# First graph layer: neighbour sum before the weight product, adjacency columns through slots

### What is the reference?

```python
def L0(x, adj, W, b):
    deg = adj.sum(axis=1)
    dis = (deg + 1e-8) ** (-0.5)
    a_norm = dis[:, None] * adj * dis[None, :]
    h = a_norm @ x
    return h @ W.T + b

x = _layernorm(x + L0(x, adj, L0_gnn_W, L0_gnn_b))
x = _layernorm(x + L1(x, adj, ...))   # masked attention of x with itself
x = _layernorm(x + L2(x, adj, adj, ...))
x = _layernorm(x + L3(x, adj, ...))
```

### Which lines change?

The order of the first layer's two products is exchanged: x is scaled by `dis` and split at once, adj times that is summed in transposed form (features on partitions, 512 nodes as streamed columns, with the later layers' `tile_product`), the sums are copied and split, and multiplied by a split W0. Pairs of row tiles are walked row by row over all four chunks, and at the end chunks 0 and 1 are finished first; the transposed adjacency passes through 13 slots instead of staying. All 16 degrees come from natural rows, through 4 slots. The weights of the second layer are loaded and split earlier, partly on ScalarE, and the order of its jobs changes.

```diff
+SLOTS0 = 13
+NATS = 4
-        order = [(q, c) for n in range(NC - 1) for q, c in
-                 [(q, n) for q in range(n)] + [(n, c) for c in range(n + 1)]]
-        order += [(NU - 1, c) for c in range(NC - 1)] + [(q, NC - 1) for q in range(NU)]
-        pairs0 = [(UJ * q + 2 * i, c) for q, c in order for i in range(UJ // 2)]
+        NP = NT // 2
+        pairs0 = [(m, c) for m in range(NP - 2) for c in range(NC)]
+        pairs0 += [(NP - 2, 0), (NP - 2, 1), (NP - 1, 0), (NP - 1, 1)]
+        pairs0 += [(m, c) for c in range(2, NC) for m in (NP - 2, NP - 1)]
...
+            def load_pair(n):
+                m, c = pairs0[n]
+                if n >= SLOTS0:
+                    sp.wait_ge(done0, n - SLOTS0 + 1)
+                sp.dma_start(A[:, n % SLOTS0, :, :], adj_halves[m, :, :, c * CW:c * CW + CW])\
+                    .then_inc(pair_loaded[n % SLOTS0], 16)
...
+            load_natural(0)
+            load_natural(1)
+            load_x(0)
+            load_pair(0)
             sp.dma_start(asa[:, :], T["a_sa"][0, :].rearrange("(k p) -> p k", p=P),
                          allow_slow_non_contiguous=True).then_inc(gw_loaded, 16)
             sp.dma_start(WsaT, weight("W_saT")).then_inc(gw_loaded, 16)
...
+            for m in range(1, NP - 3):
+                load_pair(4 * m)
+                load_pair(4 * m + 1)
+                load_natural(2 * m + 2)
+                load_pair(4 * m + 2)
+                load_natural(2 * m + 3)
+                load_x(m + 1)
+                load_pair(4 * m + 3)
...
             def product(n):
-                t, c = pairs0[n]
+                m, c = pairs0[n]
                 pe.wait_ge(low0, n + 1)
                 for r in range(2):
-                    pe.wait_ge(features0, t + r + 1)
-                    for i in range(TC):
-                        cols = slice(i * P, i * P + P)
-                        mh = MH[:, n % PAIRS0, r, cols]
-                        ml = AL[c][:, t + r, cols]
-                        for k, (m, u) in enumerate(((mh, UH), (mh, UL), (ml, UH))):
-                            last = pe.matmul(PS[:, 2 * c + i // 2, (i % 2) * D:(i % 2) * D + D],
-                                             m, u[:, t + r, :],
...
+                    pe.wait_ge(features0, 2 * m + r + 1)
+                    last = tile_product(pe, 2 * m + r, MH[:, n % PAIRS0, r, :], ML0[:, n % SLOTS0, r, :], 2 * c)
                 last.then_inc(done0, 1)
+            def rows(c):
+                TH, TL = turned_sums(c)
+                pe.wait_ge(low_a0, DK * (c + 1))
+                for j in range(TC):
+                    last = small_product(pe, PS[:, 2 * c + j // 2, (j % 2) * D:(j % 2) * D + D],
+                                         TH, TL, W0H, W0L, j)
+                    if j % 2:
+                        last.then_inc(rows_out0, 1)
...
+            product(0)
+            attention_vectors()
+            product(1)
+            product(2)
+            pe.wait_ge(gw_made, 1)
+            for n in range(3, last_pair[1] + 2):
                 product(n)
...
+            pe.wait_ge(w0_split, 1)
+            rows(0)
+            product(last_pair[2])
+            rows(1)
+            product(last_pair[3] - 1)
+            product(last_pair[3])
+            rows(2)
+            prepare_job(pe, 0)
+            prepare_job(pe, 1)
+            rows(3)
+            prepare_job(pe, 2)
+            prepare_job(pe, 3)
+            pe.wait_ge(rows_read0, 3 * TC)
+            prepare_job(pe, 4)
+            prepare_job(pe, 5)
...
+            for m in range(1, NP - 2):
+                split_pair(m)
+                low(4 * m)
+                low(4 * m + 1)
+                low(4 * m + 2)
+                sum_natural(2 * m + 3)
+                natural_pair(m + 1)
+                low(4 * m + 3)
...
+            low(n + 5)
+            low_sums(0)
+            low(n + 6)
+            low_sums(1)
+            low(n + 7)
+            take_rows(0)
+            row_variances(0)
+            low_sums(2)
+            take_rows(1)
+            normalise_rows(0)
+            row_variances(1)
+            low_sums(3)
+            normalise_rows(1)
+            job_low(v, 0)
+            job_low(v, 1)
+            take_rows(2)
+            row_variances(2)
+            job_low(v, 2)
+            job_low(v, 3)
+            take_rows(3)
+            normalise_rows(2)
+            row_variances(3)
+            job_low(v, 4)
+            job_low(v, 5)
+            normalise_rows(3)
...
-        for kind, some in (("turn", early), ("edge", early), ("turn", last), ("support", early),
-                           ("edge", last), ("support", last)):
+        for kind, some in (("turn", (0, 1)), ("edge", (0,)), ("turn", (2,)), ("edge", (1,)), ("turn", (3,)),
+                           ("edge", (2,)), ("support", (0, 1, 2)), ("edge", (3,)), ("support", (3,))):
```

More of the change, by code:

```diff
@@ L114, in graph_kernel @@
         with ExitStack() as lay:
-            XW = sb(lay, "XW", [P, NT, D])
-            AL0 = sb(lay, "AL0", [P, NT, CW], F32R)
+            sb(lay, "below_T0", [P, NT, D])
+            T0 = sb(lay, "T0", [P, NT, CW], F32R)
         UL = sb(ctx, "UL", [P, NT, D], F32R)
@@ L215, in graph_kernel @@
         with ExitStack() as lay:
-            AL = [AL0] + [sb(lay, f"AL{c}", [P, NT, CW], F32R) for c in range(1, NC)]
+            sb(lay, "below_ML0", [P, 10 * D + 4 * N])
+            ML0 = sb(lay, "ML0", [P, SLOTS0, 2, CW], F32R)
         with ExitStack() as lay:
-            A = [ring] + [sb(lay, f"A{c}", [P, NT, CW]) for c in range(1, NC)]
+            sb(lay, "below_rows", [P, 10 * D])
+            natural = sb(lay, "natural", [P, NATS, N])
+            A = sb(lay, "A", [P, SLOTS0, 2, CW])
@@ L238, in graph_kernel @@
[L238 to L247, removed]
@@ L248, in graph_kernel @@
-        xt_out, xt_copied = sem("xt_out"), sem("xt_copied")
-        xw_out, xw_copied = sem("xw_out"), sem("xw_copied")
+        W0T, WsaT = (ring[:, i, :].rearrange("p (k d) -> p k d", k=DK) for i in (10, 11))
+        avec = GW[:, 2:4, :].rearrange("p a d -> p (a d)")
+        NP = NT // 2
+        pairs0 = [(m, c) for m in range(NP - 2) for c in range(NC)]
+        pairs0 += [(NP - 2, 0), (NP - 2, 1), (NP - 1, 0), (NP - 1, 1)]
+        pairs0 += [(m, c) for c in range(2, NC) for m in (NP - 2, NP - 1)]
@@ new lines, in graph_kernel @@
+        last_pair = {c: max(n for n, p in enumerate(pairs0) if p[1] == c) for c in range(NC)}
+        x_loaded = [sem(f"x_loaded{m}") for m in range(NP)]
+        pair_loaded = [sem(f"pair_loaded{i}") for i in range(SLOTS0)]
+        nat_loaded = [sem(f"nat_loaded{i}") for i in range(NATS)]
+        nat_summed = [sem(f"nat_summed{i}") for i in range(NATS)]
+        w0_loaded, w0_high, w0_split = sem("w0_loaded"), sem("w0_high"), sem("w0_split")
+        b0_loaded, gates_loaded = sem("b0_loaded"), sem("gates_loaded")
@@ L250, in graph_kernel @@
+        w1_loaded, w1_high, w1_split = sem("w1_loaded"), sem("w1_high"), sem("w1_split")
+        deg_read, dis_ready = sem("deg_read"), sem("dis_ready")
         scaled_high, features0, bias_added0 = sem("scaled_high"), sem("features_0"), sem("bias_added_0")
         high0, low0, done0 = sem("high_0"), sem("low_0"), sem("done_0")
+        copied_a0, low_a0, rows_out0 = sem("copied_a0"), sem("low_a0"), sem("rows_out_0")
         rows_read0 = sem("rows_read_0")
         var0, roots0 = sem("var_0"), sem("roots_0")
-        def transpose_bank(c, k):
-            return (0, 2, 2, 6)[c] + k
@@ L259, in xw_bank, with turned_sums @@
[L259 to L276, removed]
+        def turned_sums(c):
+            at = NT - 2 * DK * (c % 2 + 1)
+            return T0[:, at:at + DK, :], T0[:, at + DK:at + 2 * DK, :]
@@ L295, in _, with load_x @@
-            load_x(0)
-            sp.dma_start(W0T[:, :, :], weight("W0T")).then_inc(w0_loaded, 16)
+            def load_x(m):
+                t = slice(2 * m, 2 * m + 2)
+                sp.dma_start(X[:, t, :], x_rows[:, t, :]).then_inc(x_loaded[m], 16)
+            def load_pair(n):
[4 more added lines that the diff above has]
+                    .then_inc(pair_loaded[n % SLOTS0], 16)
@@ L297, in _ @@
+            def load_natural(t):
+                if t >= NATS:
+                    sp.wait_ge(nat_summed[t % NATS], t // NATS)
+                sp.dma_start(natural[:, t % NATS, :], adj_rows[t, :, :]).then_inc(nat_loaded[t % NATS], 16)
             load_natural(0)
             load_natural(1)
[L299 to L304, removed]
+            load_x(0)
+            load_pair(0)
@@ L307, in _ @@
             sp.dma_start(WsaT, weight("W_saT")).then_inc(gw_loaded, 16)
[L308 to L330, removed]
+            load_pair(1)
+            load_pair(2)
+            load_natural(2)
+            load_pair(3)
+            load_natural(3)
+            load_x(1)
+            for m in range(1, NP - 3):
[6 more added lines that the diff above has]
+                load_pair(4 * m + 3)
+                if m == 1:
```

(317 more changed lines are left out.)

59 lines of the change are left out of this document (3 added, 56 removed).

### What did one profiled run look like?

How to read it: one execution, slowest core, us unless ns; L and a number is a source line. 1 busy time by engine, 2 the same in 40 slices (tenths; PEclk the granted TensorE clock), 3 DMA queues, 4 the chain that set the end, 5 groups by cost and what they waited for, 6 DMA issues and landing times.

```text
span 665.6 us, 10631 instructions
## 1 busy us (share of the span) xinstructions
PE 640.3 (96%) x4040; PEld 572.9 (86%) x4040; DVE 555.1 (83%) x996; ACT 395.5 (59%) x629; POOL 130.4 (20%) x140
## 2 busy tenths in 40 slices
PE   5899999999999999999998999999999999999996
PEld 4789999988899999999986778888888878888896
DVE  1766679698889899999989999889989987967666
ACT  4639933244555665665789989689678436433320
POOL 0015331144033334344336000000100110100001
PEclk9899999999999999999999999999999999999999
DMA  8999951000312213133232333212212163284501
GB/s 322 383 397 374 385 202 64 1 1 1 127 65 84 107 64 128 66 125 103 88 130 70 96 106 115 96 65 95 86 59 78 65 214 126 81 298 128 190 1 63
DMA packets 38225, 87.32 MB, mean 131 GB/s; under 512 B 3232, under 2 KB 10016, under 8 KB 34592
## 3 DMA queue, kind: packets, MB, share of 16 engines
q1 hardware_dynamic: 38176, 86.65, 37.1%
HBM read 84.55 MB, written 2.10 MB: 130 GB/s over the span
## 4 chain that ended last, share of the span: by engine, by line
PE 73%; DVE 15%; issue 3%; DMA 3%; SPq 2%; ACT 2%; POOL 1%; POOLq 0%; DVEq 0%; ACTq 0%
PE PS L160 18%; PE PS L510 13%; PE PS L871 10%; PE PS L1636 9%; PE PS L840 7%; PE PS L174 7%; PE PS L858 3%; PE PS L1650 3%; DMA X<-x 2%; DVE WL L1053 1%; PE PS L844 1%; DVE Zacc L1804 1%; DVE EL L1742 1%; DMA A<-adj 1%; DVE EM L1734 1%
## 5 line engine op out<-in xcount | busy, mean ns | idle before, releaser
L201 POOL TENSOR_TENSOR rstd<-rstd,mhalf 128x4 f32<-128x4 f32 (+1 forms) x13 | 17.4, 1340 | 329.7 <-DVE rstd L196 329.7
L510 PE MATMUL PS<-UH,MH 128*128 128x256 f32 x256 | 73.6, 288 | 2.6 <-DVE UL L594 2.6
L942 ACT ACTIVATE WH<-PS 128x512 fp32r<-128x512 f32 x64 | 37.7, 595 | 64.5 <-PE PS L858 64.4
L510 PE MATMUL PS<-UL,MH 128*128 128x256 f32 x256 | 73.1, 286 | 0.0
L510 PE MATMUL PS<-UH,AL 128*128 128x256 f32 x256 | 73.0, 285 | 0.0
L1398 ACT ACTIVATE MH<-ring 128x1024 fp32r<-128x1024 f32 x32 | 33.8, 1059 | 50.9 <-PE PS L1636 34.3
L1014 POOL TENSOR_TENSOR row_dots<-X,GW 128x256 f32<-128x256 f32 x64 | 52.7, 857 | 55.8 <-DVE X L1087 41.5
L871 PE MATMUL PS<-UH,WH 128*128 128x256 f32 x192 | 56.0, 292 | 0.3 <-DVE WL L1053 0.3
L160 PE MATMUL PS<-EH,UH 128*128 128x512 f32 x128 | 52.5, 410 | 2.7 <-DVE EL L1742 2.7
L871 PE MATMUL PS<-UH,WL 128*128 128x256 f32 x192 | 54.3, 283 | 0.0
L871 PE MATMUL PS<-UL,WH 128*128 128x256 f32 x192 | 54.3, 283 | 0.0
(11 more groups left out here) (216 smaller groups left out, 2011.4 us busy)
## 6 DMA issues: line engine op xcount, KB each, us to landing
ring<-adjT SPq DMA_DIRECT2D x20, 1024.0 KB, 5.5
ring<-adj SPq DMA_DIRECT2D x16, 1024.0 KB, 4.8
ring<-adjT SPq DMA_DIRECT2D x32, 512.0 KB, 3.6
A<-adj SPq DMA_DIRECT2D x12, 1024.0 KB, 9.7
A<-adjT SPq DMA_DIRECT2D x12, 1024.0 KB, 11.8
X<-x SPq DMA_DIRECT2D x4, 512.0 KB, 11.9
out<-X SPq DMA_DIRECT2D x3, 512.0 KB, 3.5
out<-X SPq DMA_DIRECT2D x2, 256.0 KB, 2.1
```

What stands on the lines that cost most here:

```text
L510: last = pe.matmul(PS[:, 2 * c + i // 2, (i % 2) * D:(i % 2) * D + D], m, u[:, t + r, :], start=(t + r == 0 and k == 0 and i % 2 == 0), st ...
L942: act.activation(WH[:, UJ * g:UJ * g + UJ, :].rearrange("p t i -> p (t i)"), PS[:, turn_bank(t, g), :], ACT.Copy).then_inc(turned_high, 1)
```

### How fast was the old version?

| | |
|---|---|
| median of 3 runs | 667.31 us |
| profiled execution, its own time | 667.37 us |
| its span in the trace | 665.6 us |
| TensorE busy | 640.3 us (96%), 4040 products |
| VectorE busy | 555.1 us (83%) |
| ScalarE busy | 395.5 us (59%) |
| first product of the neighbour sum starts | 19.77 us |
| DMA moved in the whole span | 87.32 MB |

### Faster or slower?

New time over old: 1.0046, so close to no change.

The changed kernel takes 670.91 us (median of 7 runs, 670.45 to 672.47) against 667.92 us for the kernel before in the same session: a ratio of 1.0046, 95% interval 1.0032 to 1.006. It is 3 us slower. These lines are of the page after; the groups are line, engine, operation, operands, count, then busy time, mean ns, and the idle time before it with what ended it.

A forecast was written before the change was run, and what follows sets the result against it. TensorE was taken as the first layer's limit before; about 10 us less work there, about 8 us of it lost again to load waits and the tail, gave 665 us, range 656 to 675.

The forecast's parts named there:

- The saved work: TensorE in the first layer: products, transposes and degree products removed, split weight products added; net about 10 us less work.
- The loads: First-layer stream, per two node tiles: 4.46 MB in 11.4 us against 11.2 us of products; 1 to 3 us of waits.
- The late start: Start of first layer: nothing runs until a row of adj is summed and x scaled and split, an estimated 15 us.
- The tail: End of first layer: all four chunks' row work stands behind the sums on VectorE; 6 us of TensorE waits.
- The alternative that was named: First layer: loads starve the column stream 1 us per tile pair, VectorE tail longer; about 674 us; slower given 0.29.

### Why the forecast of a small gain was wrong

The main cause: the change takes 11.7 us of work from TensorE, but TensorE is no longer the limit of the first layer, and it is idle or slow for 14.8 us more: 7.4 us at the end of the stream of neighbour products, where it waits for loads and row sums, 6.5 us behind the last of them, and 0.9 us at the start. With four row blocks of adj fewer to read (3.9 MB) the changed kernel took 665.5 us instead of 670.9, with ScalarE copying the last sums ahead of two other copies 667.25 us, and with both 662.1 us, against 667.9 us for the kernel before. So these two, 8.8 us together, turn a gain of 5.8 us into the measured loss of 3.0 us.

Point by point:

- *The saved work: right, and somewhat larger.* The forecast took 10 us off TensorE: 19.4 us of feature products, transposes and degree products removed, 11.5 us of weight products added, and 2 us from 384 products of 512 columns at 234 ns in place of 768 of 256 at 120 ns. The wide products came 227 ns apart, so that term was 5 us; the removed products are 18.2 us at their spacing without waits, and the sum is 11.7 us.
- *The loads: the step that failed.* The forecast set 11.4 us of loads for two node tiles against 11.2 us of products and allowed 1 to 3 us of waits; TensorE lost 7.4 us between 80 us and the last neighbour product, where it lost nothing before. With the spacing of 227 ns it is 48 x 0.227 = 10.9 us of products against 4.46 MB at 399 GB/s, 11.2 us: the loads are the limit. ScalarE's split of the adjacency, which had waited 22.9 us for TensorE, waited 28.2 us for transfers. It does not show as a steady trickle, which is what the forecast had priced. The longest wait, 2.9 us until 84.6 us, comes where the program loads two row blocks of adj and two blocks of x, 2.6 MB, between one column pair and the next; with that pair it is 3.1 MB, 7.9 us at 399 GB/s by estimate, and ScalarE's splits of the two pairs start 7.8 us apart (74.42 and 82.24 us). The kernel that read four row blocks less, which is as many as the kernel before read, was 5.4 us faster by the medians and 3.5 us by the profiles. It took out bytes and this bunch at once; the same bytes in another order were not tried.
- *The late start: nothing in the sum, and nearly right.* The forecast told of it, but its 8 us are made of the loads and the tail. The first product starts at 13.3 us where 15 us was estimated, and up to 80 us TensorE lost 17.1 us against 16.2 us before. By 28.5 us TensorE already waits for the split of the next pair, that is, it has caught up with the loads; an earlier start would, by this reading, have met them earlier. That was argued from the trace and not tried.
- *The tail: right in size, but by luck.* The forecast put 6 us of TensorE waits on VectorE's row work, which before ran under later products for three of the four chunks and now stands behind the sums for all of them. TensorE lost 6.5 us more there than before, but about half of it has another cause. From the last neighbour product to the last normalisation it was 8.6 us before (130.2 to 138.8) and 21.2 us after (119.2 to 140.4). Of these, 4.4 us are not work at all: ScalarE, idle since 112 us, held the ready sums back because two copies that wait for TensorE stood ahead of them in its program. Moving that one copy forward brought 3.7 us and left 3.1 us of the 6.5. The forecast had only VectorE's order of work in it, not ScalarE's. The 16 us behind it are VectorE without a gap; taking 2.4 us of statistics out of them brought 1.4 us in the trace, so they are a limit too, close to TensorE's own.
- *The alternative that was named* was a stream starved by 1 us for each pair of tiles and a longer tail, 674 us. Its first half came out in size (7.4 us), but as a few waits at the end of the stream rather than one for each pair; the tail was about as long as counted.

Left open: of the 14.8 us, about 9 are shown by removal. The rest, the remaining work on VectorE behind the sums and the chain from the last row sum to the last features (1.8 us of TensorE wait that stayed when the rows were not read), was only read from the traces.

### What carries over to other kernels?

When a change takes work from the busiest engine, work out the next limit with the same care as the first: here the loads stood at 11.2 us against 10.9 us per step, and four row blocks less to load were worth 5.4 us. A balance per step does not price a place where several large loads come between two that the products need. Where the order of two products is exchanged, ask which per-row work loses its cover at the end. Then read the queue of every engine at that end in program order, also of the idle ones: a ready copy behind one that waits for a later event cost 3.7 us.

### What did the runs show that was not expected?

A slow clock can be free. In the changed kernel TensorE waits 2.9 us until 84.6 us, and its granted clock is 0.73 of full speed from 84 to 88 us: products start 0.427 us apart from 85.9 to 88.9 us, the spacing of the lower level, 1.2 GHz. In the kernel with the last sums copied first, the same wait (3.0 us, until 84.6 us) is followed by a clock of 1.00 from 80 to 96 us. Yet the first product of the last pair of tiles starts at 96.93 us in the one and at 96.91 us in the other: the faster TensorE only waited more (6.3 us in place of 5.5 us), because loads and splits set that moment.
